# Attention kernel: projections as four 32-column strips, another order of work at the start, shorter root chains

## What was changed

Every projection (`make_qk`, `make_v`, `project`, and the two last ones at the end) is given to TensorE as four matmuls with 32 output columns each, in place of one with 128. Image 0's q and k are made in six pieces of 128 to 512 columns, in the order in which steps 0, 1, 4 and 8 need them; its v and its last q piece move from before the first step into steps 0, 1 and 2, and what those steps held moves on by two. The next image's pieces in image 0 move on by one step. The group means and the `keep_busy` between them stand ahead of the transposes of the weights, `keep_busy` at the start goes from 8 to 12 matmuls, and a matmul with `centre` (identity minus group average) gives the deviation from the group's mean directly. The loads change their queues, and seven of the input's loads wait for the first half of image 0. The deviation takes one VectorE link in place of three, the Newton step three instructions with a scalar chain in place of four.

```diff
-QK_FIRST = (6, 7, 8, 10)
+QK_FIRST = (7, 8, 10, 11)
 QK_LATER = (2, 3, 4, 5)
-V_FIRST = (11, 12)
+V_FIRST = (12, 13)
 V_LATER = (10, 11)
 PIECES = 2
-WARM_WEIGHTS = 8
+WARM = 12
...
+        FIRST = ((1, slice(0, P), ps_s[:, 0, 0]),
+                 (0, slice(0, BANK // 2), ps_s[:, 0, 1]),
+                 (0, slice(BANK // 2, BANK), ps_s[:, 1, 0]),
+                 (1, slice(P, BANK), ps_s[:, 2, 0]),
+                 (1, slice(BANK, N), ps_o),
+                 (0, slice(BANK, N), ps_x))
+
+        FIRST_NEEDS = {0: (1, 2), 1: (2, 2), MC // NH: (3, 2), MC: (3, 3)}
...
-            for n in range(NH):
-                cols = slice(n * BANK, (n + 1) * BANK)
-                sp.dma_start(x_sb[:, 0, 0, cols], x_d[0, 0][:, cols]).then_inc(x_first[n], DMA)
+            sp.dma_start(x_sb[:, 0, 0, 0:BANK], x_d[0, 0][:, 0:BANK]).then_inc(x_first[0], DMA)
+            sp.dma_start(w_rows[:, 0:3, :], w_qkv.rearrange("(j o) c -> o j c", j=3)).then_inc(w_in, DMA)
+
+            sp.wait_ge(x_first[0], DMA)
...
+            pool.wait_ge(const_made, 7)
+            nc.gpsimd.tensor_tensor(centre[:], ident[:], group_avg[:], ALU.subtract).then_inc(const_made, 1)
...
-            act.dma_start(w_rows[:, 0:3, :], w_qkv.rearrange("(j o) c -> o j c", j=3)).then_inc(w_in, DMA)
+            act.dma_start(x_sb[:, 0, 0, BANK:N], x_d[0, 0][:, BANK:N]).then_inc(x_first[1], DMA)
...
-            take_qk(0, 1, ps_s[:, 1, 0])
-            take_qk(0, 2, ps_o[:])
+            def take_first(i):
+
+                j, cols, src = FIRST[i]
+                wait(act, qk_done, i + 1)
+                nc.scalar.copy(qk[:, 0, j, cols], src[:, 0:cols.stop - cols.start]).then_inc(qk_by_act, 1)
+
+            take_first(0)
+            take_first(2)
             for b in range(B):
                 f = b * NH
                 for g in range(STEPS):
                     exponentials(b * STEPS + g)
+                    if b == 0 and g == 2:
+                        take_v(0, 1, ps_x[:])
+                    if b == 0 and g == 3:
+                        take_first(5)
...
-            keep_busy(WARM_WEIGHTS)
-            pe.wait_ge(w_in, 2 * DMA)
-            for j in range(4):
-                turn = nc.tensor.transpose(ps_o[:, j * P:(j + 1) * P], w_rows[:, j, :], ident[:])
-            turn.then_inc(w_turned, 1)
+            keep_busy(WARM)
+            pe.wait_ge(const_made, 8)
             def group_means(i, j):
                 cols = NORMED[i]
                 width = cols.stop - cols.start
                 pe.wait_ge(stats_ready, 2 * i + j + 1)
+                if j:
+                    wait(pe, mean_taken, i + 1)
+                else:
+                    nc.tensor.matmul(ps_x[:, 8:8 + width], centre[:], mv[:, cols, 0], start=True, stop=True)
                 nc.tensor.matmul(ps_x[:, 16 * j:16 * j + width], group_avg[:],
                                  (mv[:, cols, 0], spread[:, cols])[j], start=True, stop=True).then_inc(group_done, 1)
...
+            STRIPS = [slice(c * D, (c + 1) * D) for c in range(P // D)]
+
             def make_qk(b, i, dst):
                 j, n = PIECE[i]
                 wait(pe, xn_ready, n + 1 if b == 0 else b + 2)
-                nc.tensor.matmul(dst, w_T[:, j, :], xn[:, n * BANK:(n + 1) * BANK], start=True,
-                                 stop=True).then_inc(qk_done, 1)
+                for strip in STRIPS:
+                    made = nc.tensor.matmul(dst[strip], w_T[:, j, strip], xn[:, n * BANK:(n + 1) * BANK], start=True,
+                                            stop=True)
+                made.then_inc(qk_done, 1)
...
+            def make_first(i):
+
+                j, cols, dst = FIRST[i]
+                wait(pe, xn_ready, 2 if cols.start >= BANK else 1)
+                for strip in STRIPS:
+                    made = nc.tensor.matmul(dst[strip, 0:cols.stop - cols.start], w_T[:, j, strip], xn[:, cols],
+                                            start=True, stop=True)
...
                     m = n * MC // NH + i
-                    made = nc.tensor.matmul(dst[:, i * P:(i + 1) * P], xn[:, m * P:(m + 1) * P], w_T[:, 2, :],
-                                            start=True, stop=True)
+                    for c, strip in enumerate(STRIPS):
+                        keys = slice(m * P + c * D, m * P + (c + 1) * D)
+                        made = nc.tensor.matmul(dst[strip, i * P:(i + 1) * P], xn[:, keys], w_T[:, 2, :],
+                                                start=True, stop=True)
                 made.then_inc(v_done, 1)
...
-                nc.tensor.matmul(dst, w_T[:, 3, :], o_n[:], start=True, stop=True).then_inc(proj_done, 1)
+                for strip in STRIPS:
+                    made = nc.tensor.matmul(dst[strip], w_T[:, 3, strip], o_n[:], start=True, stop=True)
+                made.then_inc(proj_done, 1)
...
             for j in range(2):
                 group_means(0, j)
                 keep_busy(WARM_MEANS[j])
+            pe.wait_ge(w_in, 2 * DMA)
+            for j in range(4):
+                turn = nc.tensor.transpose(ps_o[:, j * P:(j + 1) * P], w_rows[:, j, :], ident[:])
+            turn.then_inc(w_turned, 1)
             pe.wait_ge(w_ready, 1)
-            make_qk(0, 0, ps_s[:, 0, 0])
-            make_qk(0, 1, ps_s[:, 1, 0])
-            make_qk(0, 2, ps_o[:])
-
+            for i in range(4):
+                make_first(i)
             scores(0)
-            make_qk(0, 3, ps_s[:, 2, 0])
-            make_v(0, 0, ps_s[:, 2, 1])
-
-            pe.wait_ge(var_ready, 1)
-            make_v(0, 1, ps_x[:])
+            make_first(4)
...
-                    if s == 0:
-
-                        qk_taken(pe, 0, 3)
-                        v_taken(pe, 0, 0)
                     scores(s + 1)
+                if s == 1:
+
+                    wait(pe, qk_by_dve, 3)
                 if s and s < B * STEPS - 1:
                     weigh(s - 1)
-                if b == 0 and g in (1, 2):
-                    if g == 1:
-                        v_taken(pe, 0, 1)
-                    group_means(1, g - 1)
+                if s == 0:
+
+                    wait(pe, var_ready, 1)
+                    make_v(0, 0, ps_x)
+                if s == 1:
+                    v_taken(pe, 0, 0)
+                    make_v(0, 1, ps_x)
+                if s == 2:
+                    v_taken(pe, 0, 1)
+                    make_first(5)
+                if b == 0 and g in (3, 4):
+                    if g == 3:
+
+                        wait(pe, qk_by_act, 3)
+                    group_means(1, g - 3)
...
-            def newton(r, var, root, tmp):
-
-                link(nc.vector.tensor_tensor(tmp[0], root, root, ALU.mult))
-                link(nc.vector.tensor_tensor(tmp[1], tmp[0], var, ALU.mult))
-                link(nc.vector.tensor_scalar(tmp[2], tmp[1], -0.5, 1.5, ALU.mult, ALU.add))
-                link(nc.vector.tensor_tensor(r, root, tmp[2], ALU.mult))
+            def newton(r, var, root, tmp, width):
+
+
+                for c in range(width):
+                    one = slice(c, c + 1)
+                    nc.vector.tensor_scalar(tmp[1][:, one], root[:, one], root[:, one], var[:, one], ALU.mult, ALU.mult)
+                link(nc.vector.tensor_scalar(tmp[2], root, -0.5, None, ALU.mult))
+                link(nc.vector.scalar_tensor_tensor(r, tmp[1], -3.0, tmp[2], ALU.add, ALU.mult))
...
-                nc.vector.tensor_copy(g_mean[:, cols], ps_x[:, 0:width])
-                link(nc.vector.tensor_tensor(dev[:, cols], mv[:, cols, 0], ps_x[:, 0:width], ALU.subtract))
-                link(nc.vector.tensor_tensor(dev2[:, cols], dev[:, cols], dev[:, cols], ALU.mult))
-                nc.vector.tensor_tensor(spread[:, cols], dev2[:, cols], mv[:, cols, 1], ALU.add).then_inc(stats_ready, 1)
+
+                for c in range(width):
+                    at = cols.start + c
+                    made = nc.vector.tensor_scalar(spread[:, at:at + 1], ps_x[:, 8 + c:9 + c], ps_x[:, 8 + c:9 + c],
+                                                   mv[:, at:at + 1, 1], ALU.mult, ALU.add)
+                made.then_inc(stats_ready, 1)
+                nc.vector.tensor_copy(g_mean[:, cols], ps_x[:, 0:width]).then_inc(mean_taken, 1)
...
-            take_first_qk(0, ps_s[:, 0, 0])
+            take_first(1)
+            take_first(3)
             channel_stats(1)
+            take_first(4)
             channel_stats(2)
-            take_first_qk(3, ps_s[:, 2, 0])
-            take_first_v(0, ps_s[:, 2, 1])
-            take_first_v(1, ps_x[:])
+            take_first_v(ps_x[:])
             link(channel_stats(3))
...
-                    if b == 0 and g == 1:
+                    if b == 0 and g == 3:
                         group_deviations(1)
-                    if b == 0 and g == 2:
+                    if b == 0 and g == 4:
                         group_variances(1)
-                    if b == 0 and g == 4:
+                    if b == 0 and g == 5:
                         group_roots(1)
```

(49 more changed lines are left out.)

## The computation

```python
xg = group_norm(x)                                  # 32 groups of 8 channels, each image
x_attn, x_skip = xg[:, :128].reshape(4, 128, 1024), xg[:, 128:]
q, k, v = split(einsum('oc,bcn->bon', w_qkv, x_attn))        # each (4, 4 heads, 32, 1024)
attn = softmax(einsum('bhdn,bhdm->bhnm', q, k) * 32 ** -0.5)
o = einsum('bhnm,bhdm->bhdn', attn, v).reshape(4, 128, 1024)
o = einsum('oc,bcn->bon', w_proj, o)
o = batch_norm(o) * gamma + beta                    # mean, var over images and positions
return x + concatenate([o, x_skip], axis=1)
```

## Where the time went without the edit

| | before |
|---|---|
| time, median of 3 | 208.76 us (208.28 to 208.77) |
| the profiled execution | 209.08 us, span 207.3 us |
| TensorE (PE) busy | 184.9 us, 89% |
| VectorE (DVE) busy | 167.2 us, 81% |
| ScalarE (ACT) busy | 155.6 us, 75% |
| chain that ended last | PE 72%, ACT 14%, DVE 4%, DMA 4% |
| second half of image 0's input landed | 5.29 us |
| projection weights landed | 7.44 us |
| copy of the turned weights (L334, ACT) | 8.17 us, takes 0.58 us |
| first projection (L478) | 11.67 us |
| first scores (L506) | 14.41 us |
| two exponentials of a step (L382) | 1.94 us |
| scores to scores, a step that waits for ACT | 2.28 us (27.83 to 30.12, for one) |

### Profiler output for the unedited kernel

The page is one execution under the profiler, slowest core; times in us unless marked ns, Lnnn a source line. Parts: engine busy times, 40 slices in busy tenths (PEclk is TensorE's granted clock), DMA queues, the critical chain, the costliest instruction groups (busy, mean ns, idle before and its releaser), DMA issues.

```text
span 207.3 us, 3271 instructions
## 1 busy us (share of the span) xinstructions
PE 184.9 (89%) x1296; PEld 57.3 (28%) x1296; DVE 167.2 (81%) x169; ACT 155.6 (75%) x185; POOL 8.9 (4%) x19
## 2 busy tenths in 40 slices
PE   4797999999999999999999999999999989999600
PEld 4644312223312222233222222233122122124200
DVE  1387899677999997588898978589987997895875
ACT  2125888788879778887888888878888888884383
POOL 3100050000000000000010000000000000000400
PEclk9999999999999999999999999999999999999955
DMA  5880000000100000000100010000300022005027
GB/s 181 312 367 0 3 0 0 3 0 3 52 5 0 2 21 35 0 2 5 51 0 3 1 52 0 3 2 7 145 6 2 2 73 83 2 25 208 26 104 304
DMA packets 6859, 10.82 MB, mean 52 GB/s; under 512 B 2748, under 2 KB 3260, under 8 KB 6844
## 3 DMA queue, kind: packets, MB, share of 16 engines
q1 hardware_dynamic: 6012, 10.35, 13.4%
q10 hardware_dynamic: 832, 0.26, 0.5%
HBM read 6.29 MB, written 4.25 MB: 51 GB/s over the span
## 4 chain that ended last, share of the span: by engine, by line
PE 72%; ACT 14%; DVE 4%; DMA 4%; issue 2%; POOL 1%; ACTq 1%; POOLq 0%
PE ps_s L506 35%; PE ps_o L522 17%; ACT probs L382 13%; PE ps_x L478 6%; PE ps_x L486 4%; PE ps_x L493 3%; DMA w_rows<-in_L_conv_w_proj 3%; PE ps_x L531 3%; DVE y_sb L937 3%; PE ps_s L478 1%; DMA sums_c<-sums 1%; PE ps_x L471 1%; DVE rec_last L873 1%; PE ps_x L538 1%; PE ps_s L486 0%
## 5 line engine op out<-in xcount | busy, mean ns | idle before, releaser
L382 ACT ACTIVATE probs<-ps_s 128x1024 f32<-128x1024 f32 x128 | 124.1, 1021 | 28.1 <-PE ps_s L506 28.1
L792 DVE TENSOR_TENSOR acc<-acc,probs 128x2048 f32<-128x2048 f32 x46 | 105.1, 2285 | 11.5 <-ACT probs L382 11.1
L506 PE MATMUL ps_s<-qk 32*128 32x512 f32 x512 | 73.0, 639 | 5.7 <-ACT probs L382 3.9
L522 PE MATMUL ps_o<-probs,v_T 128*32 128x512 f32 x512 | 67.9, 604 | 0.0
L506 PEld LDWEIGHTS ps_s<-qk 32*128 32x128 f32 x512 | 20.2, 182 | 51.2 <-ACT probs L382 27.9
L792 DVE TENSOR_TENSOR acc<-probs 128x2048 f32<-128x2048 f32 x8 | 18.3, 2291 | 10.6 <-ACT probs L382 10.6
L522 PEld LDWEIGHTS ps_o<-probs,v_T 128*32 128x32 f32 x512 | 10.3, 108 | 47.8 <-issue 23.3
L709 DVE BATCH_NORM_STATS2 stats<-x_sb 128x6 f32<-128x512 f32 x16 | 10.2, 681 | 4.6 <-DMA x_sb<-in_x 4.6
L478 PE MATMUL ps_x<-xn,w_T 128*128 128x512 f32 x24 | 13.5, 644 | 0.0
L303 POOL TENSOR_TENSOR r<-g_var,half 128x1 f32<-128x1 f32 (+2 forms) x3 | 5.0, 1655 | 101.8 <-DVE g_var L741 101.8
L457 PE MATMUL ps_s<-ident,group_avg 128*128 128x128 f32 x36 | 6.5, 349 | 2.6 <-POOL group_avg L296 2.6
(11 more groups left out here) (90 smaller groups left out, 74.9 us busy)
## 6 DMA issues: line engine op xcount, KB each, us to landing
x_sb<-in_x SPq DMA_DIRECT2D x7, 512.0 KB, 8.8
out<-x_sb SPq DMA_DIRECT2D x4, 512.0 KB, 3.0
out<-y_sb SPq DMA_DIRECT2D x8, 256.0 KB, 2.0
rec<-rec_d SPq DMA_DIRECT2D x7, 256.0 KB
x_sb<-in_x SPq DMA_DIRECT2D x2, 256.0 KB, 3.6
w_rows<-in_L_conv_w_qkv ACTq DMA_DIRECT2D x1, 192.0 KB, 3.8
sums_c<-sums SPq DMA_DIRECT2D x8, 8.0 KB
rec_d<-rec_c SPq DMA_DIRECT2D x7, 8.0 KB, 1.4
```

What stands on the lines that cost most here:

```text
L382: nc.scalar.activation(probs[:, s % RING, 2 * p:2 * p + 2], ps_s[:, (2 * s + p) % PAIRS], ACT.Exp, scale=SCALE).then_inc(exp_done, 1)
L506: made = nc.tensor.matmul(ps_s[:, (2 * s + h // 2) % PAIRS, h % 2], qk[rows, b % 2, 1, m * P:(m + 1) * P], qk[rows, b % 2, 0, n * BANK:(n ...
L522: made = nc.tensor.matmul(ps_o[rows], v_T[:, b % 2, m, rows], probs[:, s % RING, h], start=(m == 0), stop=(m == MC - 1))
L792: nc.vector.tensor_tensor(acc[:, n], old, probs[:, s % RING], ALU.add).then_inc(add_done, 1)
```

## On the chip

Change in run time: -2.6%.

The changed kernel takes 203.41 us (median of 4, 202.98 to 204.30), the kernel before 208.76 us (median of 4, 208.28 to 209.67); the ratio is 0.9744, with a 95% interval of 0.9695 to 0.9793. The profiled execution took 203.10 us with a span of 201.3 us (before 209.08 and 207.3). All ratios here are of fast executions alone: one of the four of the kernel with strips alone, 206.42 us, was in the slow state and is in its median but not in its ratio.

What follows compares the result with a forecast made beforehand. TensorE was taken to set steps with a third piece, a serial chain the time before the first step. Gains of 2.4 + 0.5 + 0.6 - 0.6 + 1.8 = 4.7 us gave 204.1 us, range 202.0 to 206.8 for 8 times in 10.

Steps and rivals of the forecast that it cites:

- a q or k projection gains 0.2 us: Images 1 to 3: strips cut each projection's hold on the chain from 1.06 to 0.86 us, 2.4 us for twelve.
- the strips bring 2.9 us in all: All projections in strips: 2.4 us for q and k, 0.5 output projections, 0.6 v pieces, minus 0.6 in ScalarE waits.
- The six output projections: Steps with two ScalarE copies, ScalarE nearly as late as TensorE: strips there counted at 0.5 us for all six.
- The six v pieces: Pieces of 1.09 us that become 32 short matmuls: counted at 0.1 us each, 0.6 in all.
- waits on ScalarE: Part of what strips save on TensorE was to come back as waits for ScalarE: minus 0.6 us.
- 32 short matmuls could run no faster than 54 ns each with their load: Each v piece would take 1.73 us, 0.75 above the count, 5.3 for seven: 209.4 us; chance of slower 0.09.
- the turned weights bind the first projection: Start: transposes behind longer warm-up and eight useless matmuls, weights' copy done at 11.6 us, first projection near 11.6 as before.
- the shorter root chain buys nothing: Start: because the weights bind the first projection, shortening the root chain was to gain nothing.
- the new start brings 1.8 us net: Second scores start near 15.4 us in place of 18.51, 3.1 earlier; third pieces in steps 1 and 2 give back 1.3.

## Afterwards

### Why the prediction was right or wrong

The kernel went from 208.76 to 203.41 us, ratio 0.9744. The forecast was 204.1, from 2.9 us by giving the projections four strips of 32 columns and 1.8 us by the new start. The total was near, but partly by luck: two errors of the split, 2.0 us too little for the strips and 1.8 too much for the start, cancelled. **The strips are the whole gain:** a projection in strips holds TensorE's chain for 0.86 us in place of 1.06, and the traces show its weights loading under the strips of the piece ahead. Put alone into the kernel before, they took it from 208.32 to 203.23 us (0.9760, 0.9736 to 0.9785). Taken out of the changed kernel, with the new start left in, they left 209.35 us, slower than the kernel before (1.0054, 1.0036 to 1.0071).

**That a q or k projection gains 0.2 us, as the sums for the softmax's divisor show it:** right. These sums, four outputs of 32, have the same 512 columns in the same form, and held the chain for 0.86 us beside 1.06. In strips the twelve projections held it for 0.86.

**That the strips bring 2.9 us in all:** too small by 2 us, the main mis-sized term. Three parts of it were off. The six output projections were put at 0.5 us, because ScalarE has two copies beside them; each gained its full 0.20, so 1.2. The six v pieces were put at 0.1 us each and gained 0.22 (0.87 in place of 1.09), so 1.3. And 0.6 us was to come back as waits on ScalarE; nothing did. Between the second and the last exponential the strips alone saved 167.43 - 162.58 = 4.85 us, all of it in the 24 steps with such a piece, 0.19 to 0.22 in each. Each of these pieces stands in a step whose length TensorE sets, by more than the 0.2 us that it lost.

**That 32 short matmuls could run no faster than 54 ns each with their load, and turn the result around (209.4 us):** this was the strongest way to the other side, and it doesn't hold. The v piece's 32 matmul instructions held the chain for 0.87 us, 27 ns each. The 54 ns came from instructions with 256 columns (8 in 0.43 us), and those with 512 take 107 (8 in 0.86): in strips, the time went with the columns at all three sizes.

**That the turned weights bind the first projection, near 11.6 us, and the shorter root chain buys nothing:** right in the mechanism, with 11.23 measured; the longer warm-up ended at 7.00 and not near 7.5. With the long VectorE chains put back, the first half of the input was still normalised before the weights were ready. With the transposes put ahead of the eight useless matmuls, the first projection moved from 11.23 to 10.53.

**That the new start brings 1.8 us net:** this step failed; it brought nothing that the medians show. The second scores did start at 15.47, 3.04 us before those of the one profile of before (18.51), which was the forecast. But the same old order with strips alone had its second scores at 16.94. The forecast took one execution's start for the kernel's. In three executions of the old order (as it was, with the new loads, with strips) the first projection started at 11.67, 10.98 and 10.20; part of that goes with when the weights land, part with how long TensorE keeps its slow pace. Beside the old order with strips, the new one is 2.50 us shorter from the first projection to the second exponential (5.44 for 7.94), but its first projection came 1.03 later (11.23 for 10.20), of which 0.70 went when the transposes were put ahead of the useless matmuls. So it wins 1.47 us up to the second exponential (16.67 for 18.14), and gives back 1.84 from there to the last (164.42 us for 162.58). The chain of the changed kernel shows what it is given back in:

```profile
17.75 1.14 PE ps_s L549 x8
18.89 1.00 PE ps_o L565 x8
19.89 0.87 PE ps_x L523 x32
20.76 1.07 PE ps_s L549 x8
21.83 1.00 PE ps_o L565 x8
22.82 0.86 PE ps_x L512 x8
23.68 1.07 PE ps_s L549 x8
24.75 1.00 PE ps_o L565 x8
25.75 0.32 PE ps_x L491 x2
26.07 0.22 PE ps_x L492 x2
26.29 1.07 PE ps_s L549 x8
```

The v piece (L523) and the q piece (L512) that left the space before the second step now make two steps 2.93 us long where 2.28 is a step that waits for ScalarE: 1.30 us, which the forecast had. The matmul with `centre` (L491), which the forecast left out, adds its own: the step from 23.68 to 26.29 is 2.61 where a step with one mean is 2.38, and the same comes back when the skip half's means are made, 2 x 0.23. That is 1.76 of the 1.84.

**Why strips gain.** Not by the number of columns computed: a whole projection has the same 512 columns. What is saved is time between two pieces, while the weights of the second load. A strip's load starts 0.43 us before its matmul, under the strips of the piece ahead; the load of a projection of 64 or 128 columns starts with its matmul. Two halves of 64 columns brought only 1.34 of the 5.25 us that strips bring over whole projections (170.70 and 172.04 us between first and last exponential, 166.79 with strips). A narrow load alone isn't enough either. `weigh` has the same strips and the same 512 columns as a q piece, but stands behind the scores, which are not strips: its loads start with its matmuls, and it holds the chain for 1.00 us. In the old order with strips a q piece that stands behind the scores does the same: load and matmul start together, 1.00 us. So of the 0.20 us, about 0.06 comes with the narrower load (1.06 to 1.00) and 0.14 with having strips ahead (1.00 to 0.86). That the early load is the cause of the 0.14 is read from the timelines beside these times; no run moved a load by itself.

The Trainium skill, TensorE: Matmul & The Clock Gate, "Step-by-step: what each phase is for", says that TensorE pulls a load of weights ahead of running matmuls when the row groups don't conflict or the load goes to the background buffer. The trace agrees for strips behind strips (0.43 us ahead). Strips, halves and whole projections all use 128 rows and stand behind the same piece, and the loads of the halves and of the whole ones start with their matmul. So here the row groups alone don't say which load comes early; the columns of the pieces matter too.

**What stays open.** Why the changed kernel without strips is 1 us slower than before in its median: 0.52 us of it is in the stretch between first and last exponential (172.04 for 171.52), the rest ahead of it, where its profiled execution had 5.37 us of useless matmuls at the start in place of the changed kernel's 4.34. Its five timed executions have spans of 207.3 to 207.9 us around the profiled 207.6, so they all started about as late; those of the kernel before, timed beside it, have 205.9 to 206.8, shorter than its one profile (207.3). Why the slow pace should last longer in this kernel isn't known.

### What to carry to other kernels

When two pieces of TensorE work follow each other, give them the same strip form: the weights of the second then load under the first, which, with the narrower load, was worth 0.20 us for each of 24 pieces here, and four times the instructions took no time that can be seen. Work moved out of a gap isn't gone: what leaves a space where nothing else could run lands in steps that TensorE then sets. Here 1.84 us of the 2.50 won were given back so, and the first projection, 1.03 us later, took more than the rest. And a serial start should be read from more than one execution before a microsecond of it is promised.

### What the runs showed that was not expected

- The pace of TensorE in the first microseconds differs from one execution to the next. The same 12 useless matmuls (24 instructions) took 4.34, 4.44, 4.49, 4.86 and 5.37 us in five executions of kernels that start alike, though the granted clock in the rows stands at 1.00, the upper level, there. At the slow pace one instruction takes 0.21 us (11 in 2.34), later 0.13 (16 in 2.03). The first mean, which waits behind them, began at 6.84 us in the first of these and at 7.86 in the last.

The rows by stretches of the changed kernel's start say it (stretch, its length, TensorE busy and count, granted clock, DMA share and GB/s):

```profile
2.66:5.00 2.34, 2.34 (x11) 1.00 0.83 259
5.00:6.00 1.00, 1.00 (x8) 1.00 0.91 201
6.00:7.00 1.00, 1.00 (x12) 1.00 1.00 401
```

TensorE is never idle in these stretches, and the instructions get closer together: 11 in 2.34 us, then 8 in 1.00, then 12 in 1.00, of which the last three are the one-column matmuls of the mean.

- The Trainium skill, TensorE: Matmul & The Clock Gate, "What's actually happening", says that the number of cold matmuls at a kernel's start varies from run to run of the same kernel. The traces agree in that the slow stretch varies: the durations above differ by 1.03 us. They don't show it as a lower granted clock.
- Matmul instructions of 128 columns, each with its load, followed each other every 27 ns when four strips ran side by side (32 of them in 0.87 us).
